# Layer-norm rows: four fp32 transposes of two tiles, split into two parts out of the bank, and three 64-row products after them

### Which function is being tuned?

```python
h = tok_ref(x, emb, W, b)             # 9 embedding rows per token, contracted with W
h = h + attn_ref(_layernorm(h), ...)  # kw1, qw1: 64 -> 64, tanh; kw2, qw2: 64 -> 32, tanh * pi
                                      # value = x @ vw.T + vb; causal sum over cos/sin features
h = h + ffn_ref(_layernorm(h), ...)   # H = gelu(x @ W1 + b1), 64 -> 256; top-1 of 8 experts,
                                      # out = probs[e] * (H @ Wd[e] + bd[e]) for the chosen e
```

### What does the change do?

A group's scaled rows are stored so that tiles s and s+4 stand side by side, 64 features each, in fp32. Four transposes per norm (eight before) bring them into one bank. ScalarE copies that bank out as fp32r (the high part), and VectorE subtracts this from the bank to give the low part. Encoder, up and values then contract over 64 rows, the two halves of the group on the two halves of the partitions, in three products: high by high, weights' low by high, weights' high by low. The second norm's transposes move to the iteration before, between the convolution and expert 5. Up goes ahead of the scores and by parts of the hidden units, and the table of banks changes to match.

```diff
-    3: [("retrieved_tok", 2), ("weights_ch", 3), ("conv_tok", 0)],
-    4: [("ffn_in0", 3), ("up0", 3), ("up2", 3), ("attn_in0", 1), ("gate", 3), ("hidden0", 1), ("value0", 1),
-        ("phase_k", 1)],
-    5: [("ffn_in1", 3), ("up1", 3), ("up3", 3), ("attn_in1", 1), ("hidden1", 1), ("gate_tok", 3), ("value1", 1),
-        ("phase_q", 1)],
+    3: [("retrieved_tok", 2), ("weights_ch", 3), ("ffn_in", 2), ("conv_tok", 0)],
+    4: [("up0", 3), ("up2", 3), ("attn_in", 1), ("hidden0", 1), ("gate_tok", 3), ("value0", 1), ("phase_k", 1)],
+    5: [("up1", 3), ("up3", 3), ("gate", 3), ("hidden1", 1), ("value1", 1), ("phase_q", 1)],
...
+            def normed_high(eng, s, job, i):
+
+                wait_full(eng, job, i)
+                S.activation(normed_hi[s][:, :], bank[BANK_OF[job]][:, :], ACT.Copy).then_inc(normed_hi_ready[s], 1)
...
                 if ffn:
                     g = i - LAG_FFN
-                    for half in range(2):
-                        copy_out(eng, halves(normed_t[2], half), f"ffn_in{half}", i)
...
                 if features:
-                    for half in range(2):
-                        copy_out(eng, halves(normed_t[1], half), f"attn_in{half}", i)
+                    normed_high(eng, 1, "attn_in", i)
...
+                tanh(0)
+                later_windows(3)
                 tanh(1)
-                later_windows(3)
-                tanh(0)
...
                 if conv and not early(i):
                     copy_out(eng, conv_ch[:, :], "conv", i)
+                if attend:
+                    normed_high(eng, 2, "ffn_in", i)
+                if conv and not early(i):
                     copy_residual()
...
                 eng.wait_ge(rstd_ready[s], g + 1)
-                chain(V.tensor_tensor(scaled[:, :, :], centred[s][:, :, :], over_last(rstd[s][:, :], D), ALU.mult))
-                hi, lo = normed[s][:, :, 0, :], normed[s][:, :, 1, :]
-                chain(V.tensor_copy(hi.bitcast(fp32r), scaled[:, :, :]))
-                V.tensor_tensor(lo, scaled[:, :, :], hi, ALU.subtract).then_inc(normed_ready[s], 1)
+                chain(V.tensor_tensor(scaled[s][:, :, :, :].rearrange("p s h d -> p h s d"),
+                                      centred[s][:, :, :].rearrange("p (h s) d -> p h s d", h=2),
+                                      over_last(rstd[s][:, :], D).rearrange("p (h s) d -> p h s d", h=2), ALU.mult))
                 chain.end()
+
+            def normed_low(eng, s, job, i):
+
+                eng.wait_ge(normed_hi_ready[s], i - (LAG_FEATURES if s == 1 else LAG_ATTEND) + 1)
+                b = BANK_OF[job]
+                V.tensor_tensor(normed_lo[s][:, :], bank[b][:, :], normed_hi[s][:, :].bitcast(fp32), ALU.subtract)\
+                    .then_inc(free[b], 1)
...
                             four = slice(4 * n, 4 * n + 4)
-                            V.tensor_tensor(value_hi[:, four, :], parts[:, :, 0, :],
+                            V.tensor_tensor(value[:, four, :],
+                                            bank[BANK_OF[job]][:, 0:4 * D].rearrange("p (t d) -> p t d", t=4),
                                             v_b[:, :].unsqueeze(1).broadcast_to([P, 4, D]), ALU.add)\
-                                .then_inc(value_part, 1)
-                            eng.wait_ge(value_part, 2 * (i - LAG_FEATURES) + n + 1)
-                            V.tensor_tensor(value[:, four, :], value_hi[:, four, :], parts[:, :, 1, :], ALU.add)\
                                 .then_inc(free[BANK_OF[job]], 1)
...
                     mask_scores(1, 0)
                     mask_scores(1, 1)
-                split_high(0, 1)
+                if features and not early(i):
+                    normed_low(eng, 1, "attn_in", i)
+                split_high(0, 2)
                 split_low(0)
-                split_high(2)
+                split_high(1)
+                split_low(2)
+                split_high(3)
                 split_low(1)
-                split_high(3)
-                split_low(2)
...
                 if features and not early(i):
                     split_features(i - LAG_FEATURES)
+                if attend and conv:
+                    normed_low(eng, 2, "ffn_in", i)
                 if conv:
                     picks(5)
...
-            def token_to_channel(src, job, i):
-
-                half = int(job[-1])
+            def token_to_channel(s, job, g, i):
+
+                pe.wait_ge(chain_ln[s], (g + 1) * LN_STEPS)
                 wait_free(pe, job, i)
-                for s in range(4):
-                    last = T.transpose(bank[BANK_OF[job]][:, s * P:(s + 1) * P],
-                                       src[:, 4 * half + s, :, :].rearrange("p a d -> p (a d)"), ident[:, :])
+                for n in range(GT // 2):
+                    last = T.transpose(bank[BANK_OF[job]][:, n * P:(n + 1) * P],
+                                       scaled[s][:, n, :, :].rearrange("p h d -> p (h d)"), ident[:, :])
                 last.then_inc(full[BANK_OF[job]], 1)
...
+                def up(part):
+
+                    if not ffn:
+                        return
+                    wait_taken(eng, "ffn_in", i - 1)
+                    for half in range(2):
+                        wait_free(eng, f"up{2 * part + half}", i)
+                    eng.sem_inc(up_begun, 1)
+                    cols = slice(part * P, (part + 1) * P)
+                    products = ((up_hi, normed_hi), (up_lo, normed_hi), (up_hi, normed_lo))
+                    for m, (w, n) in enumerate(products):
+                        for half in range(2):
+                            rows = slice(half * D, (half + 1) * D)
+                            b = BANK_OF[f"up{2 * part + half}"]
+                            last = T.matmul(bank[b][:, :], w[rows, cols], n[2][rows, :], start=(m == 0), stop=(m == 2))
+                            if m == 2:
+                                last.then_inc(full[b], 1)
...
+                def values():
+
+                    if not features:
+                        return
+                    for half in range(2):
+                        wait_free(eng, f"value{half}", i)
+                    eng.sem_inc(values_begun, 1)
+                    products = ((normed_hi, v_hi), (normed_hi, v_lo), (normed_lo, v_hi))
+                    for s in range(4):
+                        for m, (n, w) in enumerate(products):
+                            for half in range(2):
+                                rows = slice(half * D, (half + 1) * D)
+                                b = BANK_OF[f"value{half}"]
+                                last = T.matmul(bank[b][:, s * D:(s + 1) * D], n[1][rows, s * P:(s + 1) * P], w[rows, :],
+                                                start=(m == 0), stop=(m == 2))
+                                if s == 3 and m == 2:
+                                    last.then_inc(full[b], 1)
...
-                        eng.wait_ge(normed_ready[2], i - LAG_FFN + 1)
-                        token_to_channel(normed[2], "ffn_in0", i)
-                        token_to_channel(normed[2], "ffn_in1", i)
                     windows(0)
+                    up(0)
                     scores(0)
-                    up(0, 1)
                     windows(1)
-                    up(2, 3)
+                    up(1)
                     scores(1)
                     windows(2)
...
-                encode(1)
-                later_windows(3)
-                encode(0)
-                later_windows(4)
+                encode()
+                later_windows(3, 4)
...
                 later_windows(5)
-                values(0)
+                values()
                 later_windows(6, 7)
-                values(1)
...
                     convolve()
+                if attend:
+                    token_to_channel(2, "ffn_in", i - LAG_ATTEND, i)
                 experts(5)
                 if not early(i):
                     conv_back()
```

More of the change, by code:

```diff
@@ L64 @@
 BANK_OF = {job: bank for bank, jobs in BANK_JOBS.items() for job, _ in jobs}
+SPLIT_ORDER = (0, 2, 1, 3)
 def jobs_before(job, i, groups):
@@ L127, in build @@
         kq_lo = sb("kq_lo", [P, P], fp32r)
-        v_raw = sb("v_raw", [P, 3 * D])
-        v_parts = sb("v_parts", [P, 4 * D], fp32r)
+        v_raw = sb("v_raw", [P, D])
+        v_hi = sb("v_hi", [P, D], fp32r)
+        v_lo = sb("v_lo", [P, D], fp32r)
         up_hi = sb("up_hi", [P, HIDDEN], fp32r)
@@ L165, in build @@
         centred = {s: sb(f"centred{s}", [P, GT, D]) for s in (1, 2)}
[L166 to L169, removed]
+        scaled = {s: sb(f"scaled{s}", [P, GT // 2, 2, D]) for s in (1, 2)}
+        squares = {s: scaled[s][:, :, :, :].rearrange("p s h d -> p (s h) d") for s in (1, 2)}
+        normed_hi = {s: sb(f"normed_hi{s}", [P, HALF], fp32r) for s in (1, 2)}
+        normed_lo = {s: sb(f"normed_lo{s}", [P, HALF], fp32r) for s in (1, 2)}
         hidden = sb("hidden", [P, GT * P])
@@ L243, in build @@
```

(91 more changed lines are left out.)

1 line of the change is left out of this document (removed).

### What did one profiled run look like?

One profiled execution on the slowest core, in us unless ns is written; L12 is line 12 of the kernel. 1 busy time (PEld: TensorE's weight loads), 2 busy tenths in 40 slices (PEclk: granted clock), 3 DMA queues, 4 the chain that ended last, 5 costly groups with the idle time before them and its releaser, 6 DMA issues.

```text
span 644.2 us, 11075 instructions
## 1 busy us (share of the span) xinstructions
PE 565.6 (88%) x3460; PEld 389.0 (60%) x3460; DVE 514.0 (80%) x1030; ACT 356.4 (55%) x595; POOL 426.6 (66%) x436
## 2 busy tenths in 40 slices
PE   3777789999999989899999989899999989887765
PEld 2445366675757666675757666675757666555543
DVE  3066768797989899797979899797979899797872
ACT  1365676564657566564657566564657565544140
POOL 6553526959687686959587686959587671918356
PEclk9797989999999999999999999999999999999898
DMA  5731313132321403132321403132231400000000
GB/s 143 213 109 53 96 53 97 52 91 73 87 76 36 127 16 98 49 90 73 89 74 37 126 16 103 44 90 73 71 92 39 124 18 1 0 17 1 17 16 17
DMA packets 32889, 43.43 MB, mean 67 GB/s; under 512 B 24422, under 2 KB 24678, under 8 KB 32870
## 3 DMA queue, kind: packets, MB, share of 16 engines
q0 software_dynamic: 10240, 37.76, 20.9%
q1 hardware_dynamic: 22630, 5.43, 3.6%
HBM read 38.98 MB, written 4.19 MB: 67 GB/s over the span
## 4 chain that ended last, share of the span: by engine, by line
POOL 28%; PE 22%; issue 21%; DVE 17%; ACT 10%; DMA 1%; POOLq 1%; DVEq 0%; ACTq 0%
POOL window L420 14%; PE bank L992 6%; POOL add L447 4%; DVE scaled L729 4%; PE bank L962 4%; POOL rstd L436 3%; PE bank L972 3%; POOL add L449 3%; ACT normed_t L494 3%; POOL key_lo L462 2%; DVE normed L732 2%; DVE normed L731 2%; ACT L575 2%; PE bank L946 2%; PE bank L979 2%
## 5 line engine op out<-in xcount | busy, mean ns | idle before, releaser
L420 POOL DMA_INDIRECT window<-in_emb,start x128 | 141.4, 1105 | 42.2 <-issue 40.2
L436 POOL TENSOR_TENSOR rstd<-variance,minus_half 128x8 f32<-128x8 f32 x32 | 54.2, 1692 | 91.7 <-DVE variance L723 91.7
L744 DVE TENSOR_TENSOR picked<-bank,weight 128x512 f32<-128x512 f32 x128 | 85.8, 688 | 33.7 <-PE bank L992 29.9
L992 PE MATMUL bank<-down_hi,act_hi 128*128 128x512 f32 x256 | 108.0, 422 | 3.6 <-DVE picked L744 2.2
L502 ACT ACTIVATE window_t<-bank 128x512 f32<-128x512 f32 (+1 forms) x156 | 87.4, 594 | 41.7 <-PE bank L962 41.5
L962 PE MATMUL bank<-ident,window 128*128 128x128 f32 (+1 forms) x640 | 96.6, 286 | 6.5 <-DMA window<-in_emb,start 3.7
L992 PE MATMUL bank<-down_lo,act_hi 128*128 128x512 f32 x256 | 101.7, 397 | 0.0
L992 PE MATMUL bank<-down_hi,act_lo 128*128 128x512 f32 x256 | 101.7, 397 | 0.0
L447 POOL TENSOR_TENSOR add<-picked 128x512 f32<-128x512 f32 x64 | 89.2, 1393 | 7.9 <-DVE picked L744 7.9
L962 PEld LDWEIGHTS bank<-ident,window 128*128 128x128 f32 (+1 forms) x640 | 77.0, 148 | 20.8 <-DMA window<-in_emb,start 4.2
L972 PE MATMUL bank<-window_t,conv_wt 128*64 128x512 f32 (+1 forms) x320 | 73.9, 608 | 1.5 <-ACT window_t L502 1.5
(11 more groups left out here) (146 smaller groups left out, 1097.9 us busy)
## 6 DMA issues: line engine op xcount, KB each, us to landing
out_h<-result SPq DMA_DIRECT2D x16, 256.0 KB, 2.6
window<-in_emb,start POOLq DMA_INDIRECT x128, 3.9
picked<-in_wd SPq DMA_DIRECT2D x2, 256.0 KB
picked<-in_bd SPq DMA_DIRECT2D x16, 2.0 KB
picked<-in_conv_w SPq DMA_DIRECT2D x1, 144.0 KB
conv_wt<-in_conv_w SPq DMA_DIRECT2D x1, 128.0 KB
picked<-in_w SPq DMA_DIRECT2D x2, 64.0 KB
x_rows<-in_x SPq DMA_DIRECT2D x1, 64.0 KB, 1.8
```

Source lines behind the costliest of these rows:

```text
L420: eng.indirect_dma_start(out=window[:, t, 0:WINDOW], out_offset=None, in_=emb, in_offset=bass.IndirectOffsetOnAxis(ap=start8[:, t:t + 1], ...
L436: G.tensor_tensor(rstd[s][:, :], variance[s][:, :], minus_half[:, :], ALU.pow)\
L744: V.tensor_tensor(picked[:, t, :].rearrange("p (e d) -> p e d", e=EXPERTS), bank[BANK_OF[job]][:, :].rearrange("p (e d) -> p e d", e=EXPERTS),
L992: last = T.matmul(bank[b][:, :], a[:, k, cols], w[:, k, :], start=(k == 0 and n == 0), stop=(k == 1 and n == 2))
```

### How fast was the old version?

| | |
|---|---|
| median of three runs | 645.74 us (645.12 to 647.32) |
| the profiled execution | 645.96 us, span 644.2 us, mean granted clock 0.98 |
| TensorE matmul busy | 565.6 us (88%), 3460 instructions |
| VectorE busy | 514.0 us (80%), 1030 instructions |
| GpSimd busy | 426.6 us (66%), 436 instructions |
| ScalarE busy | 356.4 us (55%), 595 instructions |
| chain that ended last | POOL 28%, PE 22%, issue 21%, DVE 17%, ACT 10% |

### What happened to the run time?

Change in run time: +7.8%.

The changed kernel takes 696.73 us (691.94 to 698.57), against 645.43 us (643.84 to 647.32) for the kernel before: a ratio of 1.078 (95% interval 1.074 to 1.082), slower by 51 us.

A forecast was written before the change was run, and what follows sets the result against it. It took TensorE and VectorE as almost unbroken; TensorE's 1.0 us and VectorE's useful 1.0 us, less 0.44 us and ScalarE round trips given back, were judged 0.75 us a group, 12 us over sixteen: 634 us, range 624 to 645.

The forecast's parts named there:

- a saving of 0.75 us a group: Steady groups: likeliest net saving, within 0.55 to 1.1 us; sixteen groups give 12 us.
- TensorE's work shrinks by 1.0 us a group: TensorE: transposes save 0.87 us, up and encode together 0.7, values cost 0.6 more; net 1.0 us less per group.
- the rival with 0.11 us for each of 24: Values: short products cost 0.11 us, not 0.067, 1.0 us more a group; VectorE awaits ScalarE's copies; near 650 us; slower 0.10.
- The break ahead of the first norm's transposes goes: First norm: transposes directly follow scaling, without 1.7 us of cast and subtraction, removing TensorE's 0.61 us break.
- Later ends are then set by VectorE and TensorE: Chain after the first norm's transposes: once the 0.61 us break goes, VectorE and TensorE set later ends.
- The wait ahead of the scores stays about as it is: Before first scores: 1.15 us break awaiting VectorE's last pick; second norm's transposes add 0.44 us ahead of VectorE's tail.
- VectorE loses 2.2 us of work a group: VectorE: norm passes and half the value adds go, two subtractions come; 2.2 us less, some 1.0 ahead of first pick.

### Why was the prediction wrong?

I forecast 634 us, faster, from a saving of 0.75 us a group. It is 696.73 us, slower by 51 us, 3.81 us a group.

**The main cause is TensorE's clock.** Because TensorE stands still twice in each group, for 1.8 and mostly 1.9 us, the granted clock falls from 2.4 to 1.2 GHz, and in the steady part it stays there for 6.0 us in an average group of 40 us (72 us between 110 and 590 us, twelve groups). At half the clock that is 3.0 us lost, out of 3.8 us. When both waits were filled with useless products and everything else was left alone, the steady clock went from 0.93 to 1.00 and the kernel from 696.73 to 669.17 us. The first wait is ahead of the scores, for VectorE's last pick. The second is new: the values wait for VectorE's reduction of the gate's logits, which holds their bank. With the values moved behind expert 0 the second wait went and the kernel took 670.16 us; with useless work in the first as well, 649.35 us at a steady clock of 1.00. Whether waits of this length would do it without the change's products of 64 rows around them is open.

The Trainium skill, in "TensorE: Matmul & The Clock Gate", under "A second HAM failure mode: psum-queue depth-cycling", tells of a kernel in which TensorE pauses briefly between groups of matmuls as PSUM banks go round, so often that its clock swings between the two levels. This trace agrees: both waits are for a bank, and the clock is 1.00 or 0.50 with nothing between.

Where the time of one group went, by TensorE's timeline from start to start, mean of seven groups, in us. "Stands still" holds the useless products where there are any:

| | before | after | both waits filled | values late, wait filled |
|---|---|---|---|---|
| transposes of the norms | 1.89 | 0.95 | 0.95 | 0.94 |
| up and encode | 3.44 | 2.83 | 2.60 | 2.58 |
| values | 0.99 | 1.81 | 1.46 | 1.46 |
| experts | 11.84 | 12.97 | 11.97 | 12.05 |
| window transposes | 4.51 | 5.81 | 4.56 | 4.90 |
| stands still | 2.04 | 3.81 | 4.35 | 2.59 |
| one group | 36.18 | 39.99 | 37.54 | 36.20 |

From after to both waits filled, the group loses 2.45 us: 2.99 us of clock go, 0.54 us of standing still come. So the 3.81 us are 2.99 for the clock and 1.77 for longer waits, less 1.31 us of work on the norms and their products, and 0.36 for the rest.

Step by step:

- **TensorE's work shrinks by 1.0 us a group: right.** At full clock, transposes, up, encode and values fall from 6.32 to 4.98 us. Two 64-row products do share a slot: up's pairs of 512 columns start 0.23 us apart, as single 128-row products did. The values need 1.46 us, where I had 1.6, and the rival with 0.11 us for each of 24 would have needed 2.6.
- **The break ahead of the first norm's transposes goes: right.** It was 0.61 us and is nothing.
- **"Later ends are then set by VectorE and TensorE", with nothing new to wait for: this step failed.** I read the change of the order of the work and not the change of the table of banks. The gate's logits now lie in the bank of value 0, and all values need both banks. VectorE reads the logits at 414.45 us, and TensorE is ready 1.87 us before its values start.
- **The wait ahead of the scores stays about as it is: mis-sized.** It grew from 1.15 to 1.79 us. VectorE's tail, its last operations of an iteration, ends in the pick that the scores wait for. I had given 0.44 us for the second norm's transposes in front of it and nothing else. From the end of the convolution, where the next two rows start (before, then after), to the first scores it was 7.35 us and is 8.65 us, within 0.03 us in every group between 140 and 500 us, and 8.65 us with both waits filled as well:

```profile
402.89 0.50 PE L992 MATMUL bank<-down_hi,act_hi 128*128 128x512 f32 x1
```

```profile
394.04 0.66 PE L955 MATMUL bank<-ident,scaled 128*128 128x128 f32 x4
```

  TensorE itself is ready for the scores later than before, 6.86 us after the convolution instead of 6.20, so that 0.64 of the 1.30 us become waiting. About 0.4 of the 1.30 us are the transposes, as forecast. Another 0.68 us, the larger part, are a collision in the tail: the mean of the first norm, an operation on 8 columns that took 0.45 to 0.47 us before, now takes 1.13 to 1.16 us in every steady group. It meets GpSimd's 512-column add, which it did not meet before:

```profile
398.40 1.15 DVE L721 TENSOR_SCALAR neg_mean<-sums 128x8 f32<-128x8 f32 x1
```

```profile
398.23 1.29 POOL L450 TENSOR_TENSOR add<-picked 128x512 f32<-128x512 f32 x1
```

  Both end within 0.03 us of each other; before, it ended with a shorter add, at 407.07 and 407.04 us. The Trainium skill says in "SBUF — State Buffer", under "SBUF: two separate sides", that VectorE and GpSimd share a pair of ports, and that when VectorE's operation is in a mode with two ports or has two inputs in SBUF, whichever of the two engines starts first holds the pair for its whole instruction. These ends agree with it; no row shows in which mode the mean ran, and no run here took the collision away.
- **The clock was not in the sum at all: this step failed too, and cost the most.** The kernel before ran at 1.00 through its steady part with waits of 1.15, 0.61 and 0.29 us in each group, and I took that for a property of the kernel. With the longer waits of the changed kernel it is 0.93. My rival for the slower side named short products and waits for ScalarE and ended at 650 us; it was off by 47 us for the same reason.
- **VectorE loses 2.2 us of work a group: right, and of no use.** Its busy time fell by 37.3 us, 2.3 a group. The rival's waits of VectorE for ScalarE's copies came, 45.8 us in all where there were none, but off the chain: in the group shown the one of 2.46 us ahead of the tail is followed by another 0.72 us of waiting for the residual.
- **A gain of 0.75 us would be left without the clock: wrong as well.** With the new wait removed and the other filled, a group takes 36.20 us. The 1.34 us saved on the norms are used up by 0.55 us more standing still (2.59 for 2.04) and by other work of TensorE: 0.39 us more for the window transposes, 0.21 for the experts and 0.32 for the transposes on the way back to tokens. Seen from the convolution, its end to the first scores takes 1.30 us more (8.65 for 7.35), and the rest of the group 1.28 us less. VectorE's tail sets the moment of the scores.

Left open is what decides, besides the length of a wait, whether the clock falls. About 1.8 us ahead of the scores lowered it in three of twelve groups of the changed kernel, in all twelve with the values moved behind expert 0, and in nine of twelve with them moved behind windows 6 and 7 only, where it also fell once with no wait above 0.39 us in the 10 us before. Without the change's products, four single waits of 1.79 to 1.90 us at this place left it at 1.00, and waits of 1.56 to 1.70 us lowered it in four groups of nine. The narrow products next to the wait and the moment at which it comes are both possible, and no run separated them.

### What carries over to other kernels?

When a change takes work from TensorE in a kernel that TensorE nearly fills, look at where it will stand still instead, and for how long. Waits of up to 1.46 us cost only themselves in the kernel before; two near 1.8 us in the changed kernel cost 3.0 us more each group, through the clock. When the table of buffers changes, go through it job by job and ask who frees each buffer last: one line that put the logits ahead of the values cost more than all the saved products gave. A test is cheap: put useless products into the wait, and if the kernel gets faster by doing more and the granted clock in the profile comes back, the clock is the cause.

### What did the runs show of the hardware?

- Useless work made the kernel faster: 196 products of 512 columns more, and 27.6 us less.
- In the kernel before, a wait of 1.6 us ahead of the values left the clock at 1.00 in all eleven steady groups, one of 2.1 us there lowered it in three of twelve, and one of 1.56 to 1.70 us ahead of the scores in four of nine. The same length does not mean the same clock.
- At full clock, products of 64 rows and 64 columns ran in pairs 0.11 us apart, hardly faster than the scores' pairs of 256 columns (0.12 us): a quarter of the columns saved next to nothing. Pairs of the scores' products of 128 columns started 0.06 to 0.11 us apart.
- VectorE's mean on 8 columns took mostly 0.17 us in the second norm, and 1.13 to 1.16 us in the first, where it met GpSimd's 512-column add and ended with it.
